# Relative attention: the maximum directly behind the fourth key tile, the shift at the end of a step, exponentials in halves

## What was changed

- TensorE: in step t the order becomes scores 0 and 1, row transpose of tile t - 2, scores 2, (in every eighth step `sum_quarter`, one step later than before), scores 3, shift of tile t - 2, tile transposes of tile t - 1.
- VectorE: the big maximum of tile t comes first, then the second maximum of tile t - 1, then the side work, then the split.
- ScalarE: each exponential is made in two halves of 128x512, one for each bank, and each half waits for its half of the shift; the scores wait for each half by itself. The copy of a quarter's output moves from VectorE to ScalarE.
- The banks of a tile follow its number over all examples, and heads are paired a, a + 8 where they were a, a + 1, so that the loads of the stacks take runs of eight heads.

```diff
--- before.py
+++ after.py
@@ -386,13 +386,9 @@
         def out_bank(a):
             return PS[:, 6, 3 * P:4 * P] if a == "win" else PS[:, 7, P:2 * P]
 
-        def tile_bank(par, t):
-            if t < 0:
-                par, t = 1 - par, t + NS
-            return 2 * ((t if par == 0 else -t) % 3)
+        def tile_bank(g):
+            return 2 * (g % 3)
 
         @block.sync
         def _(sp):
@@ -438,11 +434,10 @@
                 if a == "rel":
                     for n, name in enumerate(("qe", "qo")):
                         sp.dma_start(q_stack[par][64 * n:64 * n + 6 * DH], scr[a, name]).then_inc(s_stk[a], 16)
-                        k_half = scr[a, "k"].rearrange("p (a n) t -> p a n t", n=2)[:, :, n]
-                        sp.dma_start(k_pair[par][64 * n:64 * n + 6 * DH], k_half).then_inc(s_stk[a], 16)
-                        q_half = scr[a, "q"].rearrange("p (a n) t -> p a n t", n=2)[:, :, n]
-                        dst = q_pair[par][64 * n:64 * n + 6 * DH].rearrange("p (a n) t -> p a n t", n=2)[:, :, n]
-                        sp.dma_start(dst, q_half).then_inc(s_stk[a], 16)
+                        heads = slice(n * HT, n * HT + HT)
+                        sp.dma_start(k_pair[par][64 * n:64 * n + 6 * DH], scr[a, "k"][:, heads]).then_inc(s_stk[a], 16)
+                        sp.dma_start(q_pair[par][64 * n:64 * n + 6 * DH, heads], scr[a, "q"][:, heads])\
+                          .then_inc(s_stk[a], 16)
                 else:
                     sp.dma_start(q_stack[par][SHIFT:SHIFT + 2].rearrange("p h t -> p (h t)"), zrow_d)\
                       .then_inc(s_stk[a], 16)
@@ -920,16 +915,25 @@
                 act.wait_ge(s_gd, B + e + 1)
                 nc.scalar.activation(tc[:, 5], tc[:, 4], ACT.Exp).then_inc(s_ge, 1)
 
+            def copy_quarter(e, q):
+                act.wait_ge(s_pv["rel"], e * 4 + q + 1)
+                if e * 4 + q >= 1:
+                    act.wait_ge(s_ort["rel"], e * 4 + q)
+                ident_of(o_raw["rel"][:, :, q * P:q * P + P],
+                         PS[:, 7, :].rearrange("p (g l) -> p g l", g=4)).then_inc(s_or["rel"], 1)
             def second_layer(i, par, first, final):
                 for t in range(NS):
                     if t % NSQ == 0 and not (first and t == 0):
-                        act.wait_ge(s_pv["rel"], i * 4 + t // NSQ)
-                    act.wait_ge(s_rsh, i * NS + t + 1)
-                    b = tile_bank(par, t)
+                        e, q = (i, t // NSQ - 1) if t else (i - 1, NT - 1)
+                        copy_quarter(e, q)
+                    b = tile_bank(i * NS + t)
                     l = t % NSQ * LB
-                    nc.scalar.activation(pr[:, :, :, l:l + LB],
-                                         PS[:, b:b + 2, :].rearrange("p b (k h l) -> p (b k) h l", k=2, h=H),
-                                         ACT.Exp).then_inc(s_ex["rel"], 1)
+                    for n in range(2):
+                        act.wait_ge(s_rsh, 2 * (i * NS + t) + n + 1)
+                        nc.scalar.activation(pr[:, 2 * n:2 * n + 2, :, l:l + LB],
+                                             PS[:, b + n, :].rearrange("p (k h l) -> p k h l", k=2, h=H),
+                                             ACT.Exp).then_inc(s_ex["rel"], 1)
                     at = t + 2
                     if at % NSQ == 3 and at > 3:
                         copy_quarter_back(i, "rel", at // NSQ - 1)
@@ -953,6 +957,7 @@
                 second_layer(u * 2 + 1, 1, False, False)
                 second_layer(u * 2 + 2, 0, False, False)
             second_layer(B - 1, 1, False, True)
+            copy_quarter(B - 1, NT - 1)
             copy_quarter_back(B - 1, "rel", NT - 1)
 
 
@@ -1396,7 +1401,7 @@
                     return i * NS + t
 
                 def max_tile(t):
-                    b = tile_bank(par, t)
+                    b = tile_bank(tile(t))
                     dve.wait_ge(s_rs, tile(t) + 1)
                     src = PS[:, b:b + 2, :].rearrange("p b (k c) -> p c (b k)", k=2)
                     if t >= 2 or not first:
@@ -1407,41 +1412,34 @@
                     dve.wait_ge(s_rmt, tile(t) + 1)
                     v.tensor_reduce(cm[:], PS[:, 6, 0:2 * P].rearrange("p (c k) -> p c k", c=2), AX.X, ALU.max,
                                     negate=True).then_inc(s_rc, 1)
+                def split_row(t):
                     dve.wait_ge(s_rct, tile(t) + 1)
                     src = PS[0:2, 6, 2 * P:3 * P]
                     if t >= 1 or not first:
-                        dve.wait_ge(s_rsh, tile(t))
+                        dve.wait_ge(s_rsh, 2 * tile(t))
                     v.tensor_copy(crow[0:2], src).then_inc(s_link2, 1)
                     dve.wait_ge(s_link2, tile(t) + 1)
                     v.tensor_tensor(crow[32:34], src, crow[0:2], ALU.subtract).then_inc(s_rcs, 1)
-                def copy_quarter(e, q):
-                    dve.wait_ge(s_pv["rel"], e * 4 + q + 1)
-                    v.tensor_copy(o_raw["rel"][:, :, q * P:q * P + P],
-                                  PS[:, 7, :].rearrange("p (g l) -> p g l", g=4)).then_inc(s_or["rel"], 1)
 
                 def add_quarter(e, par, q):
                     dve.wait_ge(s_ao, e * 4 + q + 1)
                     dve.wait_ge(s_bo, e + 1)
                     v.tensor_tensor(res[par][:, q], PS[:, 7, P:2 * P], res[par][:, q], ALU.add).then_inc(s_x2, 1)
 
-                for t in range(NS):
-                    if t >= 1 or not first:
-                        max_row(t - 1)
-                    max_tile(t)
+                def between(t):
                     q = t // NSQ - 1
                     if q >= 0 or not first:
                         e, p, n = (i, par, q) if q >= 0 else (i - 1, 1 - par, NT - 1)
-                        if t % NSQ == 1:
-                            copy_quarter(e, n)
                         if t % NSQ == 2:
                             normalise_quarter(e, "rel", n)
                         if t % NSQ == 4:
                             add_quarter(e, p, n)
                     if final:
-                        if t == 5:
+                        if t == 7:
                             plan(1)
-                        continue
+                        return
                     if t == 8:
                         combine(i + 1, 1 - par)
                     if t == 9:
@@ -1462,9 +1460,17 @@
                         weigh(i + 1, 1)
                     if t == T_RANK:
                         number(i + 1, 1)
+                for t in range(NS):
+                    max_tile(t)
+                    if t >= 1 or not first:
+                        max_row(t - 1)
+                    between(t)
+                    if t >= 1 or not first:
+                        split_row(t - 1)
                 if final:
                     max_row(NS - 1)
-                    copy_quarter(i, NT - 1)
+                    split_row(NS - 1)
                     normalise_quarter(i, "rel", NT - 1)
                     add_quarter(i, par, NT - 1)
 
@@ -1891,12 +1897,12 @@
 
                 def scores(t, kt):
                     l0 = t * LB
-                    if kt == 0 and (t >= 3 or not first):
-                        pe.wait_ge(s_ex["rel"], tile(t) - (2 if t >= 1 else 1))
-                    out = PS[:, tile_bank(par, t) + kt // 2, kt % 2 * 2 * P:kt % 2 * 2 * P + 2 * P]\
+                    if kt % 2 == 0 and tile(t) >= 3:
+                        pe.wait_ge(s_ex["rel"], 2 * (tile(t) - 3) + kt // 2 + 1)
+                    out = PS[:, tile_bank(tile(t)) + kt // 2, kt % 2 * 2 * P:kt % 2 * 2 * P + 2 * P]\
                         .rearrange("p (h l) -> p h l", h=H)
-                    for h in range(0, H, 2):
-                        mm(out[:, h:h + 2, :], kp[:, h // 2, kt * P:kt * P + P], qp[:, h:h + 2, l0:l0 + LB],
+                    for h in range(HT):
+                        mm(out[:, h::HT, :], kp[:, h, kt * P:kt * P + P], qp[:, h::HT, l0:l0 + LB],
                            start=(kt % 2 == 0 and h == 0), stop=True, skip_group_check=True)
                     for u in range(LB // 2):
                         c = kt * P + T - 1 - (l0 + 2 * u)
@@ -1907,6 +1913,8 @@
                         last.then_inc(s_rs, 1)
 
                 def transpose_tile_max(t):
+                    if tile(t) >= 1:
+                        pe.wait_ge(s_rcs, tile(t))
                     pe.wait_ge(s_rm, tile(t) + 1)
                     for c in range(2):
                         last = nc.tensor.transpose(PS[:, 6, c * P:c * P + P], mcol[:, t % 2, c * P:c * P + P],
@@ -1919,15 +1927,16 @@
 
                 def shift(t):
                     pe.wait_ge(s_rcs, tile(t) + 1)
-                    bank = tile_bank(par, t)
+                    bank = tile_bank(tile(t))
                     for k in range(4):
                         for c in range(2):
                             last = mm(PS[:, bank + k // 2, (k % 2) * 2 * P + c * P:(k % 2) * 2 * P + c * P + P],
```

(42 more changed lines are left out.)

## The computation

```python
def _L1_attn_ref(x, Wq, bq, Wk, bk, Wv, bv, Wo, bo, rel_emb):
    q, k, v = split_heads(lin(x, Wq, bq)), split_heads(lin(x, Wk, bk)), split_heads(lin(x, Wv, bv))
    idx = r[None, :] - r[:, None] + (MAX_LEN - 1)
    rel = rel_emb[idx]
    qk = jnp.einsum('bhld,bhrd->bhlr', q, k) / np.sqrt(HEAD_DIM)
    qk = qk + jnp.einsum('bhld,lrd->bhlr', q, rel)
    att = jax.nn.softmax(qk, axis=-1)
    out = jnp.einsum('bhlr,bhrd->bhld', att, v)
    return lin(out.transpose(0, 2, 1, 3).reshape(B, L, D_MODEL), Wo, bo)
```

## Baseline

| | |
|---|---|
| time, median of 3 runs | 4805.89 us (4803.95 to 4807.17) |
| the profiled execution, its span | 4804.83 us, 4803.0 us |
| granted TensorE clock, mean of the span | 0.914 |
| busy share of the span: PE, DVE, ACT, POOL | 77%, 55%, 28%, 27% |
| first and last exponential of the stage (L930) | start at 2096.0 and 4296.7 us, 512 in all |
| big maximum `mcol` (L1404), x512 | mean 1,224 ns |
| second maximum `cm` (L1408), x512 | mean 423 ns |
| split `crow` (L1414, L1416), x512 each | mean 279 and 280 ns |
| exponential (L930), 128x1024, x512 | mean 1,024 ns |

### Profiler output for the unedited kernel

The page is one execution under the profiler, slowest core; times in us unless marked ns, Lnnn a source line. Parts: engine busy times, 40 slices in busy tenths (PEclk is TensorE's granted clock), DMA queues, the critical chain, the costliest instruction groups (busy, mean ns, idle before and its releaser), DMA issues.

```text
span 4803.0 us, 142075 instructions
## 1 busy us (share of the span) xinstructions
PE 3700.2 (77%) x64161; PEld 2990.3 (62%) x64161; DVE 2630.3 (55%) x6134; ACT 1349.4 (28%) x1909; POOL 1298.6 (27%) x1400
## 2 busy tenths in 40 slices
PE   4777777777777767658888898888888888799950
PEld 2555555555555545457777787777777877676630
DVE  6566565555565542246656666666666656653322
ACT  1333333333333323212222222222222222223310
POOL 3232233232222223331221222122212221202237
PEclk9999999999999989879999998999999999899985
DMA  3333333333433315333333312333333123304333
GB/s 74 81 73 66 64 67 65 83 73 76 77 66 64 62 39 152 115 66 68 69 64 62 66 49 45 59 69 69 63 61 64 46 43 69 72 19 135 127 106 101
DMA packets 262142, 346.54 MB, mean 72 GB/s; under 512 B 51832, under 2 KB 225880, under 8 KB 256864
## 3 DMA queue, kind: packets, MB, share of 16 engines
q1 hardware_dynamic: 223968, 250.64, 26.3%
q0 software_dynamic: 31424, 85.75, 5.8%
q10 hardware_dynamic: 6144, 1.06, 0.1%
HBM read 185.35 MB, written 150.91 MB: 70 GB/s over the span
## 4 chain that ended last, share of the span: by engine, by line
PE 51%; DVE 26%; issue 9%; ACT 5%; DMA 4%; POOL 3%; SPq 1%; ACTq 0%; DVEq 0%; POOLq 0%
PE ps L1934 5%; DVE mcol L1404 5%; PE ps L1903 5%; DVE negmax L1178 5%; DVE cm L1408 4%; PE ps L1899 4%; PE ps L1925 3%; PE ps L1912 3%; PE ps L1918 3%; PE ps L1840 3%; DVE negmax L1226 3%; ACT probs L841 3%; POOL probs L783 2%; PE ps L1660 2%; PE ps L2024 2%
## 5 line engine op out<-in xcount | busy, mean ns | idle before, releaser
L930 ACT ACTIVATE probs<-ps 128x1024 f32<-128x1024 f32 x512 | 524.3, 1024 | 1553.3 <-PE ps L1925 1553.3
L1903 PE MATMUL ps<-q_stack,rel_stack 128*128 128x32 bf16 x16384 | 829.7, 193 | 73.4 <-issue 73.4
L1903 PEld LDWEIGHTS ps<-q_stack,rel_stack 128*128 128x128 bf16 x16384 | 629.7, 101 | 62.5 <-issue 62.5
L1404 DVE TENSOR_REDUCE mcol<-ps 128x256 f32<-128x1024 f32 x512 | 626.6, 1224 | 57.6 <-PE ps L1903 41.0
L1178 DVE TENSOR_REDUCE negmax<-ps 128x1 f32<-128x384 f32 (+6 forms) x528 | 408.5, 798 | 165.5 <-PE ps L1601 162.1
L1408 DVE TENSOR_REDUCE cm<-ps 128x2 f32<-128x256 f32 x512 | 216.5, 423 | 375.9 <-PE ps L1912 367.9
L1899 PE MATMUL ps<-k_stack,probs 128*128 128x32 bf16 x8192 | 370.5, 178 | 60.9 <-DMA k_stack<-scr_rel_q 41.1
L841 ACT ACTIVATE probs<-ps 128x512 f32<-128x512 f32 (+2 forms) x512 | 338.9, 702 | 224.3 <-PE ps L1644 221.7
L1899 PE MATMUL ps<-k_stack,o_raw_win 128*128 128x32 bf16 x8192 | 369.8, 178 | 29.3 <-issue 20.4
L1899 PEld LDWEIGHTS ps<-k_stack,probs 128*128 128x128 bf16 x8192 | 332.5, 98 | 92.3 <-issue 75.5
L1899 PEld LDWEIGHTS ps<-k_stack,o_raw_win 128*128 128x128 bf16 x8192 | 331.5, 98 | 54.1 <-issue 36.4
(11 more groups left out here) (307 smaller groups left out, 7117.8 us busy)
## 6 DMA issues: line engine op xcount, KB each, us to landing
yd<-probs SPq DMA_DIRECT2D x78, 256.0 KB, 2.2
scr_mla_q<-q_plain SPq DMA_DIRECT2D x96, 128.0 KB, 2.4
scr_mla_k<-k_parts SPq DMA_DIRECT2D x96, 128.0 KB, 2.4
q_stack<-scr_mla_q SPq DMA_DIRECT2D x16, 768.0 KB
k_stack<-scr_mla_k SPq DMA_DIRECT2D x16, 768.0 KB
scr_win_q<-q_plain SPq DMA_DIRECT2D x96, 128.0 KB, 2.4
scr_win_k<-k_parts SPq DMA_DIRECT2D x96, 128.0 KB, 2.4
q_stack<-scr_win_q SPq DMA_DIRECT2D x16, 768.0 KB
```

The source lines that it names most:

```text
L930: nc.scalar.activation(pr[:, :, :, l:l + LB], PS[:, b:b + 2, :].rearrange("p b (k h l) -> p (b k) h l", k=2, h=H), ACT.Exp).then_inc(s_ex[ ...
L1404: v.tensor_reduce(mcol[:, t % 2], src, AX.X, ALU.max).then_inc(s_rm, 1)
L1903: last = mm(out[:, :, 2 * u:2 * u + 2], rel_stack[:, c:c + P], qe[:, :, l0 + 2 * u:l0 + 2 * u + 2], start=False, stop=True, skip_group_che ...
```

## Expected

Plain relative-attention steps were taken as bound by a serial two-engine loop, then by a new bank loop; 60 to 87 us over 512 steps plus near 20 from side work, together about 85, gave 4,722 us, range 4,655 to 4,795.

## On the chip

New time over old: 0.9746, so faster.

| | before | after |
|---|---|---|
| time, median | 4804.92 us (4796.92 to 4807.17) | 4679.50 us (4675.56 to 4690.58) |
| ratio, 95% interval | 1 | 0.9746 (0.9728 to 0.9763) |
| span of the profiled execution | 4803.0 us | 4677.9 us |
| first to last big maximum of the stage | 2091.9 to 4292.6, 2200.7 us | 2092.8 to 4161.4, 2068.6 us |

The kernel is 2.5% faster, 125 us. The stage accounts for 132 us; the stretches ahead of it and behind it are longer by 0.9 and 6.1 us, which was not looked into.

A forecast was written before the change was run, and what follows sets the result against it.

The forecast's parts named there:

- the old loop would be cut: Relative attention, plain step: a serial loop through two engines, `cm` reductions 3.17 us apart; the new order takes tile transposes out.
- a new bank loop: Plain step: shift at the step's end, exponential, then scores into its bank, restarting 1.17 us behind the shift's start; step 3.04.
- 0.12 to 0.17 us saved in every step, 60 to 87 us: Relative attention: a plain step takes 3.0 to 3.05 us; the saving is multiplied by all 512 tile steps.
- the sum of a quarter only moves: Relative attention: the sum of a quarter, 128 matmuls, changes place only; no time was priced for it.
- Steps with side work: VectorE combining or picking, some 8 of 32 steps: hides 0.36 us in the row transpose's trip; 0.1 to 0.2 more, near 20.
- The forecast's two terms: Steps with VectorE side work: the plain step's saving of 0.12 to 0.17 us, plus 0.1 to 0.2 more.
- its own addition: Relative attention: 60 to 87 us from 512 steps and near 20 from side-work steps, taken together as about 85 us.
- Longer runs in the stack loads: Stack loads in the relative attention: longer runs are not on the path, so no saving was priced.
- The way to a slower kernel: Bank loop: a halved exponential costing 0.9 us instead of 0.69 makes a step 3.25 us, the kernel near 4,847; slower 0.10.

## Afterwards

### Why the prediction was right in direction and short by a third of the gain

**The main cause.** The measured 125 us come from two separate things. First, the new order of work shortens the steps inside an example by about 97 us in the stage's trace: a plain step fell from 3.17 to 2.98 us, and the steps with side work on VectorE by 0.36 us each on average. Second, the bank ring saves 2.3 us at each of 15 edges between examples, 34.8 us in the trace: 2.0 us of stall, and the rest from score matmuls that no longer run at the clock's lower level (1.2 GHz) behind it. The rest of the program is 7 us longer. With the ring alone put into the kernel before, it took 4765.57 us, ratio 0.9923 (0.9899 to 0.9947). With only the two reductions on VectorE put back into their old order in the changed kernel, it took 4790.37 us, and the ratio to the kernel before was 0.9977. With each exponential in one piece again it took 4922.52 us, in one run. So the plain step needs the halves, and the steps with side work need the order of the maxima. TensorE's order was not put back by itself.

**That the old loop would be cut: right, though in a plain step not by the order of the maxima.** The forecast said that a plain step was held by a serial loop of `cm`, row transpose, split, big maximum and tile transposes, and that the new order takes the tile transposes out of it. TensorE's waits for `cm` were 107.9 us in 1,500 us before, and are not in the list after. But the forecast gave the credit to the big maximum that starts behind the fourth key tile with `cm` right after it, and in a plain step that isn't what pays: with the two reductions in their old order, 128 of 240 steps without side work still took 2.99 or 3.00 us. There TensorE's new order, with the halves, is enough.

**That a new bank loop (shift, exponential, scores into the same banks) would bind, at 3.0 to 3.05 us a step: right, and a little too slow.** The forecast had scores restart 1.17 us behind the shift's start, with a halved exponential of up to 0.69 us, taken from a ScalarE pass with a bias operand (688 ns). The trace has 1.08 us, the half took 0.596, and the step 2.98. That this loop is the limit was shown both ways: with the exponentials of half the heads left out, the halves took 0.384 us, a plain step 2.81 and the kernel 4631.93 us; with one whole exponential of 1.02 us a plain step took 3.64 and the kernel 4922.52 us.

**0.12 to 0.17 us saved in every step, 60 to 87 us: right in size for plain steps, wrong in that it was spread over all 512.** A plain step saved 0.19 us. But "the sum of a quarter only moves" failed: a step with the sum went from 6.55 to 6.70 us, so the sum added 3.38 us to a plain step of 3.17 before and 3.72 to one of 2.98 after. The 128 matmuls themselves take 3.62 us in both traces, from their start to the next scores. A likely reading, not tested: before, part of them fell into time in which TensorE would have waited for the maxima; in the changed kernel it waits only for the exponential, ahead of the scores, and the sum comes behind that. It cost 9.5 us over the three such steps per example that have no pauses. Leaving out the edges and the steps with side work, the stage saved 46 us (46.9 + 8.6 - 9.5).

**Steps with side work, 0.1 to 0.2 us more than a plain step, near 20 us extra: the mechanism right, the size a little low.** Nine kinds of steps, not eight, saved 51.5 us, 0.36 us each on average. The forecast's two terms give about 0.30 for each. The kernel with the reductions in their old order shows where the order matters: it took 102.6 us more in these steps, and a plain step stayed at 3.00 us.

**The edge between examples: the missing term.** The change was described as banks that follow a tile's number over all examples, and the forecast had no price for it. The special case in the code before, a shift ahead of the scores at an example's first step, was the sign: it put shift, whole exponential and four key tiles in a row once per example, 5.40 us instead of 3.17. Put back into the changed kernel, this order made the edge 5.79 us and the kernel 4699.63 us (ratio 0.9800, 0.9773 to 0.9827). In the kernel before, the clock also fell to its lower level (1.2 GHz) behind the stall at 14 of the 15 edges: the one edge at the full clock took 5.05 us, the others up to 5.47. These 35 us are most of what the forecast lacks: it said 85 us off, and 125 were measured. The other part is in its own addition: 60 to 87 and near 20 give 80 to 107 us, and it took 85, near the low end, without a reason; inside the examples the stage saved 97.

**Longer runs in the stack loads are not on the path: not quite.** Paired a, a + 8 alone, the kernel before took 4783.27 us, ratio 0.9980 (0.9965 to 0.9994). In its trace the difference lies in pauses of TensorE during those loads (148.5 us against 164.0). But their sum differs as much between kernels with the same loads, and in the changed kernel it is 165.6 us. So a gain of 10 us from the pairing is measured, its cause is open, and no such gain is seen in the changed kernel.

**The way to a slower kernel, a halved exponential of 0.9 us: did not come.** It took 0.596. The road itself is there: with the exponential unhalved the kernel was slower than before by 119 us.

### What to carry to other kernels

When one loop between engines is cut, price the next loop before the change: here shift, exponential and scores into the same bank, whose length is set by the smallest piece that frees a bank, on an engine that was only 28% busy. Look at the steps that aren't typical, by place in the outer loop: the edge is one step in 32 and gave 34.8 of the 132.1 us. Put work that needs no answer into the time in which an engine waits for one; here it paid where VectorE had side work. A stall can also lower TensorE's clock for the work behind it, so that removing it gives back a little more than the stall.

### What the runs showed of the hardware

**An exponential costs about 0.17 us beside its length.** From PSUM, 128x256 took 384 ns, 128x512 596, and 128x1024 1,023: 0.83 ns a column and 0.17 us beside it. Halving 512 exponentials therefore raised ScalarE's time for them from 524.3 to 555.8 us only: two short ones in a row overlap (two halves took 1.08 us, not 1.19).

**TensorE pauses for 2 to 10 us once or twice in nearly every example, with no wait that the profile shows.** In the kernel before (timeline):

```profile
3029.95 0.40 PE L1903 MATMUL ps<-q_stack,rel_stack 128*128 128x32 bf16 x8 [8.02 <-issue]
...
3041.65 0.37 PE L1912 MATMUL ps<-ident,mcol 128*128 128x128 f32 x1 [5.87 <-issue]
```

They come at steps 25 to 27, once or twice in each of the first 15 examples, 164.0 us in all, while the stacks of the next example are being loaded. The last example loads no stacks, and has none. The DMA view of 3015 to 3045 us (busy tenths in 40 slices, queues with packets, MB and share):

```profile
DMA  0489949029999999959649149999999700000000
...
q8 instruction: 3, 0.05, 0.9%
```

The 16 engines are busy with the stacks' packets for most of the time until about 3038 us, and only 3 packets of the instruction queue pass in these 30 us. The Trainium skill, "Runtime: NRT & Kernel Launch", section "Instruction fetch mechanics", says that an engine's sequencer fetches its next block of instructions through a DMA queue of its own while it executes the present one, and that the cost is mostly hidden. The place of the pauses would agree with such a fetch standing behind the loads; their size, 164 us or 3.4% of the span, does not agree with a hidden cost. Neither is shown: no row names the pauses as a fetch, and the loads were not moved to see whether the pauses follow.

**The clock fell behind the stall at the edge, and stayed at its upper level without it.** In the kernel before, TensorE stood idle twice in an edge step, for 0.78 us ahead of the shift and 1.29 us (weight loads) ahead of the scores, and in 14 of 15 edges the granted clock then was at 0.50 (1.2 GHz) for part of the step, as in the row of 3060.40 to 3063.70 us above. With the ring alone changed, and in the changed kernel, no edge has it; with the ring undone in the changed kernel all 15 have it. Over the stage, before and after (from, to, us; busy us and instructions of PE, PEld, DVE, ACT, POOL; then the granted clock, DMA share, GB/s):

```profile
2092.00:4293.00 2201.00, 1874.21 (x47305) 1716.29 (x47302) 1377.90 (x3152) 572.45 (x633) 477.55 (x483) 0.92 0.29 57
```

```profile
2092.00:4162.00 2070.00, 1787.52 (x47328) 1640.51 (x47324) 1291.02 (x3086) 631.38 (x1205) 477.75 (x484) 0.94 0.30 61
```

The granted clock was 0.92 before and 0.94 after. So a denser TensorE lost none of its clock, and of the 34.8 us saved at the edges about 5 are the clock's.
